# A decoder layer on one core: x is loaded into the residual rows, the query's bias is a row on TensorE, and each step has a new order

## The chip, the core and the metric

One Trainium2 chip; the kernel uses one of its cores. The metric is the time of one execution on the device in microseconds (us); the median of several runs is compared.

## What is computed

64 sequences of 64 tokens (4096 tokens of width 256, f32) pass through one decoder layer with a mixture of experts:

```python
h = layernorm(x)                       # per token
q, k = (q@fq1+b)*(q@fq2+b), (k@fk1+b)*(k@fk2+b)     # q,k,v = h@wq, h@wk, h@wv, 16 heads of 16
s = where(causal, q k^T * dk**-0.5, 0);  o = s v    # linear attention in a sequence
x = x + (o * rsqrt(mean(o*o)+eps) * norm_w) @ wo    # mean over a head
Q = layernorm(x)@Wq + bq;  K, V = ctx@Wk + bk, ctx@Wv + bv
x = x + softmax(over the heads of one token, Q K^T) V @ Wo + bo
h = rmsnorm(layernorm(x));  shared and routed experts (top 4 of 32) on h, added to x
```

(The line on `Q`, `K`, `V` is written for what matters here; Q's bias `bq` is the one that the change moves.)

## The kernel before

The 4096 tokens are 32 tiles of 128 rows. The work ahead of the experts is a software pipeline: `pipeline(eng, step)` writes out 39 steps for each engine, and step n works on tile n - lag for eight stages with lags 0 to 7: `A0` (load x, layer norm, transpose), `A1` (the fused query and key weights, the value, the scores `s_ps` and their product `o_ps`), `A2` (head norm, output projection, x + ...), `B` (second layer norm, Q projection), `T1` (the 16 x 16 scores of the second attention, softmax), `T2` (weighted values), `C1` (output projection, third norm, shared expert, router logits), `C2` (top 4, positions, scatter). So at any time eight tiles are in flight, and each engine runs its part of all eight in an order written out by hand in its `step(st)`. Semaphores (`s["..."]`) join the engines; `st.wait(name, lag)` waits for the tile of that stage. A full step is one with all stages on: steps 7 to 31.

Per step TensorE runs `w_f` x `xT` (L552, 2 x 8 matmuls of 128x128, banks QQ and KK), transposes (`flip`, L512: att, x1n, hrow, xn), projections (L517), 64 matmuls of 32x32 for the weighted values (L526, `weighted`, in three pieces of 6, 5 and 5 columns) and 64 for the scores (L537, `scores`, pieces of 4, 6 and 6), the scores of the first attention (L611, `s_ps`), `TA` (L627, L630: ctx x Wk|Wv) and the shared expert (L664). Each f32 matmul is two instructions on the engine, each with its weight load, so a count of x128 in the trace is 64 matmuls of one weight load and one multiply twice. The bias of `Wo` is a row on TensorE already (L579: `ident` x `b_x`, 128x256).

The tile buffer `x_t` has two halves. SyncE loads tile n in step n as soon as tile n - 2 has been added to its residual row (L413 to L415: `x1_ok` of A2), and `c_t` (the context, transposed) once `kv_ps` of that tile is done (L418 to L420). VectorE takes the statistics of x at the end of the step (L1082), ScalarE makes `xn` (L763) and TensorE flips it (L512). The sum x + attention goes to `resid` (L1011); its statistics follow a step later, in stage B (L954, L963), and ScalarE makes `x1n` from them at the beginning of its step (L774 to L763), ahead of `tq` and `tk` (L781, L788). VectorE adds the bias of Q while it copies Q out of PSUM into the padded `q_p` (L1107).

The second half of `resid` holds zeros at first: in steps 0 to 3 ScalarE's queue writes them over the 33.5 MB of `expert_rows` (L771, 16 transfers of 2 MB, four a step). GpSimd scatters the tokens to their experts' lists (L1278, L1285: eight indirect transfers a step, after `slot_ok`). After the pipeline, a plan is made, then 160 blocks of expert work, then the sum of each token's four results. These parts are not changed.

## Time and profile before

| | us |
|---|---|
| median of 3 runs (1137.04 to 1140.25) | 1139.55 |
| the profiled execution | 1135.34 |
| its span | 1133.7 |
| TensorE busy | 916.8 (81%) |
| TensorE weight loads, beside it | 721.7 (64%) |
| VectorE busy | 677.0 (60%) |
| ScalarE busy | 495.5 (44%) |
| GpSimd busy | 436.1 (38%) |

A page of the profile gives for each engine the time in which it executed, and for each gap in front of an instruction what ended it. A gap marked "issue" is one in which the engine waited for nothing that the profile knows. On an engine that runs its instructions in a fixed order, a gap costs time if the engine is the one that the others end up waiting for. Times within the span are from its start.

### The profile page before, as it was taken

Reading aid. Unit: us, or ns where it says so; the run is one execution under the profiler, and the core shown is the slowest. Engines: PE = TensorE matmul, PEld = TensorE weight load, DVE = VectorE, ACT = ScalarE, POOL = GpSimd, SP = SyncE. Lnnn points to the kernel's source line nnn. Section 1 sums busy time; section 2 is a strip of 40 time slices with the busy share of each in tenths; the row PEclk is TensorE's granted clock in tenths of the full one; section 3 lists DMA queues with packets and bytes.
Section 4 is the critical chain, followed back from the end, with each engine's and each line's share of the span. In section 5 each row is a group of like instructions: output and inputs, shape, how many; then the busy total and the mean of one; then the engine's idle time right before and its main releaser. Section 6 shows DMA issues by size and latency. Waiting matters only on the chain.

```text
span 1133.7 us, 38934 instructions
## 1 busy us (share of the span) xinstructions
PE 916.8 (81%) x14299; PEld 721.7 (64%) x14299; DVE 677.0 (60%) x2070; ACT 495.5 (44%) x1798; POOL 436.1 (38%) x485
## 2 busy tenths in 40 slices
PE   2767998999899998999989986754999999999300
PEld 2546676676776776767767764543888888888200
DVE  1114676777677767776787766751444444444598
ACT  1324455454554554545545443211555555555100
POOL 4000023343443533534435344561555555555200
PEclk9768999999999999999999997765999999999755
DMA  6996154311111111111111121411445455454598
GB/s 235 426 428 271 32 168 109 116 44 36 49 36 40 49 36 41 44 35 51 34 40 48 36 77 62 114 46 53 150 159 160 155 162 158 154 162 157 189 325 271
DMA packets 83092, 140.49 MB, mean 124 GB/s; under 512 B 14560, under 2 KB 67424, under 8 KB 80864
## 3 DMA queue, kind: packets, MB, share of 16 engines
q1 hardware_dynamic: 62688, 66.64, 19.6%
q0 software_dynamic: 17920, 37.84, 9.7%
q10 hardware_dynamic: 2304, 33.56, 7.0%
q8 instruction: 120, 1.97, 0.8%
q14 instruction: 60, 0.49, 0.2%
HBM read 62.29 MB, written 75.69 MB: 122 GB/s over the span
## 4 chain that ended last, share of the span: by engine, by line
PE 61%; DVE 17%; issue 8%; ACT 5%; DMA 3%; POOL 3%; ACTq 1%; DVEq 1%; SPq 0%; POOLq 0%
PE S L730 7%; PE QQ L715 6%; PE KK L715 6%; PE S L517 6%; PE QQ L552 5%; PE KK L552 5%; PE QQ L526 4%; DVE w L1220 3%; PE TB L512 3%; PE TB L664 3%; DMA x_t<-in_x 2%; PE TA L517 2%; DVE w L1077 2%; PE S L579 2%; PE S L657 2%
## 5 line engine op out<-in xcount | busy, mean ns | idle before, releaser
L1321 POOL DMA_INDIRECT results<-v_s,dcol x160 | 153.4, 959 | 135.1 <-issue 90.5
L1278 POOL DMA_INDIRECT expert_rows<-hrow,slot x128 | 123.8, 967 | 177.7 <-DVE slot L1094 139.4
L1285 POOL DMA_INDIRECT token_lists<-tid,slot x128 | 122.7, 959 | 39.0 <-issue 39.0
L1293 POOL TENSOR_TENSOR resid<-resid,y 128x256 f32<-128x256 f32 x32 | 23.1, 723 | 271.4 <-DVE y L1026 256.7
L730 PE MATMUL S<-w,v_t 128*128 x320 | 102.1, 401 | 0.2
L715 PE MATMUL QQ<-w,kblk 128*128 x320 | 83.3, 383 | 0.0
L715 PE MATMUL KK<-w,kblk 128*128 x320 | 82.9, 382 | 0.0
L526 PEld LDWEIGHTS QQ<-pr_t,v_s 32*32 32x32 f32 x4096 | 47.4, 111 | 53.2 <-issue 53.2
L1182 DVE COPY v_s<-S 128x256 f32<-128x256 f32 x160 | 68.0, 425 | 21.7 <-PE S L730 6.8
L537 PEld LDWEIGHTS KK<-w 32*32 32x32 f32 x4096 | 45.1, 107 | 55.0 <-issue 52.8
L526 PE MATMUL QQ<-pr_t,v_s 32*32 32x32 f32 x4096 | 57.4, 199 | 24.9 <-issue 19.7
L821 ACT ACTIVATE r_a<-mv_a 128x1 f32<-128x1 f32 x32 | 6.5, 203 | 156.2 <-DVE mv_a L1085 153.6
L552 PEld LDWEIGHTS QQ<-xT,w 128*128 128x128 f32 x512 | 67.9, 207 | 2.8 <-ACT xT L750 0.9
L552 PE MATMUL QQ<-xT,w 128*128 128x128 f32 x512 | 67.9, 290 | 0.5 <-ACT xT L750 0.5
L1175 DVE TENSOR_TENSOR ao<-QQ,ao 128x128 f32<-128x128 f32 x80 | 23.3, 291 | 70.4 <-ACT ao L867 69.4
L552 PE MATMUL KK<-xT,w 128*128 128x128 f32 x512 | 63.5, 278 | 0.0
L1175 DVE TENSOR_TENSOR ao<-KK,ao 128x128 f32<-128x128 f32 x80 | 23.3, 292 | 67.0 <-ACT ao L867 67.0
L552 PEld LDWEIGHTS KK<-xT,w 128*128 128x128 f32 x512 | 60.9, 195 | 0.0
L730 PEld LDWEIGHTS S<-w,v_t 128*128 128x128 f32 x320 | 47.8, 188 | 20.5 <-issue 6.0
L537 PE MATMUL KK<-w 32*32 32x32 f32 x4096 | 56.4, 196 | 5.0 <-issue 4.8
L715 PEld LDWEIGHTS KK<-w,kblk 128*128 128x128 f32 x320 | 55.2, 193 | 4.3
L715 PEld LDWEIGHTS QQ<-w,kblk 128*128 128x128 f32 x320 | 55.2, 193 | 4.2
(226 smaller groups left out, 2183.7 us busy)
## 6 DMA issues: line engine op xcount, KB each, us to landing
expert_rows<-resid ACTq DMA_DIRECT2D x16, 2048.0 KB, 26.8
soft<-expert_rows SPq DMA_DIRECT2D x160, 128.0 KB, 2.0
w<-results SPq DMA_DIRECT2D x32, 512.0 KB, 4.7
w<-in_w SPq DMA_DIRECT2D x5, 2048.0 KB
x_t<-in_x SPq DMA_DIRECT2D x32, 128.0 KB
c_t<-in_ctxT SPq DMA_DIRECT2D x32, 128.0 KB, 2.2
out<-soft SPq DMA_DIRECT2D x32, 128.0 KB, 3.5
results<-v_s,dcol POOLq DMA_INDIRECT x160
```

What stands on the lines that cost most here:

```text
L512: last = nc.tensor.transpose(bank[:, k * P:(k + 1) * P], src[:, k * P:(k + 1) * P], ident[:])
L517: last = mm(bank, lhs[:, k, :], w[:, k], start=(k == 0 and not biased), stop=(k == KC - 1))
L526: done = mm(QQ[r, c * PADW:(c + 1) * PADW], v_s[r, st.par(T2), c, :], pr_t[r, c, :], start=True, stop=True)
L537: done = mm(KK[r, c * PADW:(c + 1) * PADW], q_t[r, c].rearrange("p h t -> p (h t)"), k_t[r, c].rearrange("p h t -> p (h t)"), start=True, ...
L552: last = mm(bank[:, (f * KC + c) * P:(f * KC + c + 1) * P], w_f[:, n + f, k, c * P:(c + 1) * P], xT[:, k, :], start=(k == 0), stop=(k == K ...
L715: last = mm(bank[:, 0:D], xgT[:, st.par(1), k, :], w13[:, bass.ds(e, 1), k, :].rearrange("p o f -> p (o f)"), start=(k == 0), stop=(k == K ...
L730: mm(S[:, 2 + st.par(3), 0:D], agT[:, st.par(3), :], w2[:, bass.ds(e, 1), :].rearrange("p o d -> p (o d)"), start=True, stop=True).then_in ...
L1175: tt(ag[:, st.par(1), :], (QQ, KK)[st.par(1)][:, FF:2 * FF], sg[:, st.par(1), :], ALU.mult).then_inc(s["ag_ok"], 1)
L1182: nc.vector.tensor_copy(eo[:, st.par(3, 4), :], S[:, 2 + st.par(3), 0:D]).then_inc(s["eo_ok"], 1)
L1278: gp.indirect_dma_start(out=expert_rows_d, out_offset=bass.IndirectOffsetOnAxis(ap=slot[:, st.par(C3), k:k + 1], axis=0), in_=hrow[:, st.p ...
L1285: gp.indirect_dma_start(out=list_d, out_offset=bass.IndirectOffsetOnAxis(ap=slot[:, st.par(C3), k:k + 1], axis=0), in_=tid[:, st.par(C3), ...
L1321: gp.indirect_dma_start(out=results_d, out_offset=bass.IndirectOffsetOnAxis(ap=dcol[:, st.par(SCATTER, 8):st.par(SCATTER, 8) + 1], axis=0) ...
```

## The change

x no longer goes through a buffer: six transfers (`X_PARTS`: 1, 1, 6, 8, 8 and 8 tiles) put it straight into the rows of `resid`; the first four are issued at the start of the program and in steps 0 and 1, the last two in step 10, once the zeros have been read out (`z_in`). The statistics, `xn` and the sum read `resid`. The bias of Q becomes a third matmul of the projection, 128x256 on TensorE, and ScalarE copies Q into `q_p`. The second norm's statistics (`st_b`, `mv_b`) and `x1n` move from stage B into A2, that is from the beginning of the next step into the step of the sum; so does the copy of K and V (`kv_cp`). The head norm's `rsqrt` moves on ScalarE from the end of a step to the beginning of the next, and every engine's step is written in another order. The list tables get a buffer of their own (`lists`). The increments of `tick` (`gate`) inside the steps go.

```diff
-        x_t = sb("x_t", [P, 2, D])
+        lists = sb("lists", [P, 2, D])
...
         s = {n: sem(n) for n in names}
-        x_in = [sem("x_in0"), sem("x_in1")]
+        X_PARTS = [(0, 1), (1, 2), (2, 8), (8, 16), (16, 24), (24, 32)]
...
-            def load_tile(t, par):
-                sp.dma_start(x_t[:, par, :], x_d[bass.ds(t * P, P), :]).then_inc(x_in[par], 16)
-                sp.dma_start(c_t[:, par, :, :], ctxT_d[:, :, bass.ds(t * P, P)]).then_inc(c_in[par], 16)
+            def load_x(part):
+                a_, b_ = X_PARTS[part]
+                sp.dma_start(resid[:, a_:b_, :], x_d[a_ * P:b_ * P, :].rearrange("(t p) d -> p t d", p=P)).then_inc(x_in[part], 16)
             for t in range(2):
-                load_tile(t, t)
+                load_x(t)
+                sp.dma_start(c_t[:, t, :, :], ctxT_d[:, :, bass.ds(t * P, P)]).then_inc(c_in[t], 16)
             sp.dma_start(w_v[:], a["wvT"].rearrange("(k p) d -> p k d", p=P)).then_inc(s["w_in"], 16)
...
-                if not st.fixed or 2 <= st.n < NT:
-                    st.wait("x1_ok", A2)
-                    gate(sp, s["tick"])
-                    sp.dma_start(x_t[:, st.q, :], x_d[bass.ds(st.n * P, P), :]).then_inc(x_in[st.q], 16)
+                if st.n < 2:
+                    load_x(2 + st.n)
+                if st.n == HEAD:
+                    sp.wait_ge(z_in, 16 * FILLS)
+                    load_x(4)
+                    load_x(5)
...
                     flip(TB, x1n, "x1T_ps")
+                if st.on(C1):
+                    st.wait("s_ok", A2)
+                    mm(S[:, 2, 0:D], ident[:], b_x[:, 3, :], start=True, stop=False)
+                    st.wait("attT_ok", C1)
+                    project(S[:, 2, 0:D], attT, W_o, "Wo_ps", biased=True)
+                if st.on(A2):
...
+                    st.wait("oT_ok", A2)
+                    project(S[:, 3, 0:D], oT, w_o, "wo_ps")
...
                 if st.on(T2):
                     st.wait("prt_ok", T2)
                     st.wait("vs_ok", T2)
                     st.wait("qf_ok", A1)
                     st.wait("ao_ok", T2 + 1)
-                    gate(pe, s["tick"])
-                    weighted(st, 0, 6)
-                if st.on(C1):
-                    st.wait("s_ok", A2)
-                    mm(S[:, 2, 0:D], ident[:], b_x[:, 3, :], start=True, stop=False)
-                    st.wait("attT_ok", C1)
-                    project(S[:, 2, 0:D], attT, W_o, "Wo_ps", biased=True)
-                weighted(st, 6, 11)
-                if st.on(A2):
-                    st.wait("oT_ok", A2)
-                    project(S[:, 3, 0:D], oT, w_o, "wo_ps")
-                weighted(st, 11, NP)
+                    for c in range(NP):
+                        for j in range(4):
+                            r = slice(PADW * j, PADW * (j + 1))
+                            last = mm(QQ[r, c * PADW:(c + 1) * PADW], v_s[r, st.par(T2), c, :], pr_t[r, c, :],
+                                      start=True, stop=True)
+                    last.then_inc(s["av_ps"], 1)
...
-                    scores(st, 0, 4)
+                    scores(st, 0, 8)
...
-                scores(st, 4, 10)
-                if st.on(A2):
-                    mm(TA[:], c_t[:, st.par(A2), 1, :], W_kv[:, 1].rearrange("p n d -> p (n d)"), start=False, stop=True
-                       ).then_inc(s["kv_ps"], 1)
-                scores(st, 10, NP)
-                if st.on(C1):
-                    st.wait("h_ok", C1)
-                    st.wait("acc_ok", C2)
-                    st.wait("pk_ok", C2)
...
-                if st.on(B):
-                    st.wait("attT_ok", C1)
-                    st.wait("s_ok", A1)
-                    st.wait("x1T_ok", B)
-                    project(S[:, 1, 0:D], x1T, W_q, "Q_ps")
+                scores(st, 8, NP)
                 if st.on(A0):
                     st.wait("xn_ok", A0)
                     st.wait("qf_ok", A1)
                     st.wait("ao_ok", T2)
                     flip(QQ, xn, "xT_ps")
...
                     last.then_inc(s["o_ps"], 1)
+                if st.on(B):
+                    st.wait("attT_ok", C1)
+                    st.wait("s_ok", A1)
+                    st.wait("x1T_ok", B)
+                    mm(S[:, 1, 0:D], ident[:], b_x[:, 0, :], start=True, stop=False)
+                    project(S[:, 1, 0:D], x1T, W_q, "Q_ps", biased=True)
+                if st.on(C1):
+                    st.wait("h_ok", C1)
+                    st.wait("acc_ok", C2)
+                    st.wait("pk_ok", C2)
+                    st.wait("x1T_ok", B)
+                    flip(TB, hrow[:, st.par(C1), :], "hT_ps")
+                if st.on(A1):
+                    st.wait("osq_ok", A1)
+                    mm(S[:, 0, D:2 * D], headmask[:], osq[:], start=True, stop=True).then_inc(s["ms_ps"], 1)
                 if st.on(C1):
                     st.wait("hT_ok", C1)
...
                         act.dma_start(fill[f], zeros).then_inc(z_in, 16)
-                if st.on(B):
-                    st.wait("mv_b_ok", B)
-                    A_(r_b[:, 2:3], mv_b[:, 0:1], ACT.Identity, scale=-1.0)
-                    rsqrt((r_b[:, 0:1], r_b[:, 1:2]), mv_b[:, 1:2], eps[:, 0:1], 1.0, st, "ln_b_ok", "r_b_ok", B)
-                    normal(x1n, row(st, B), mv_b, r_b, st, "b", B)
+                if st.on(A2):
+                    st.wait("ms_ps", A2)
+                    rsqrt((osq[:], r_o[:]), S[:, 0, D:2 * D], eps[:, 0:1], 1.0 / DK, st, "ln_o_ok", "r_o_ok", A2)
...
                     last.then_inc(s["kf_ok"], 1)
+                if st.on(A0):
+                    st.wait("mv_a_ok", A0)
+                    A_(r_a[:, 2:3], mv_a[:, 0:1], ACT.Identity, scale=-1.0)
+                    rsqrt((r_a[:, 0:1], r_a[:, 1:2]), mv_a[:, 1:2], eps[:, 0:1], 1.0, st, "ln_a_ok", "r_a_ok", A0)
+                    st.wait("xT_ps", A1)
+                    normal(xn, row(st, A0), mv_a, r_a, st, "a", A0)
                 if st.on(C1):
...
-                    copy(hT[:], tiles(TB[:, 0:D]), "hT_ok")
+                if st.on(A2):
+                    st.wait("mv_b_ok", A2)
+                    A_(r_b[:, 2:3], mv_b[:, 0:1], ACT.Identity, scale=-1.0)
+                    rsqrt((r_b[:, 0:1], r_b[:, 1:2]), mv_b[:, 1:2], eps[:, 0:1], 1.0, st, "ln_b_ok", "r_b_ok", A2)
+                    st.wait("x1T_ps", B)
+                    normal(x1n, row(st, A2), mv_b, r_b, st, "b", A2)
                 if st.on(A0):
                     st.wait("xT_ps", A0)
                     copy(xT[:], tiles(QQ[:, 0:D]), "xT_ok")
+                if st.on(A1):
+                    st.wait("o_ps", A1)
+                    A_(osq[:], S[:, 0, 0:D], ACT.Square).then_inc(s["osq_ok"], 1)
...
+                    copy(hT[:], tiles(TB[:, 0:D]), "hT_ok")
+                if st.on(B):
+                    st.wait("Q_ps", B)
+                    st.wait("qt_ok", B + 2)
+                    copy(q_p[:, st.par(B), :, 0:DK], heads(S[:, 1, 0:D]), "Q_cp")
...
                     st.wait("pr_ok", T2)
                     st.wait("av_ps", T2 + 1)
                     nc.vector.transpose(pr_t[:].rearrange("p c i -> p (c i)"), pr.rearrange("p c i -> p (c i)")
                                         ).then_inc(s["prt_ok"], 1)
-                if st.on(B):
-                    st.wait("x1_ok", B)
-                    gate(v, s["tick"])
-                    nc.vector.bn_stats(st_b[:], row(st, B)).then_inc(s["st_b_ok"], 1)
-                if st.on(T1):
-                    st.wait("Q_cp", T1)
-                    st.wait("sc_ps", T1 + 1)
-                    nc.vector.transpose(q_t.rearrange("p c h t -> p h c t"), q_p[:, st.par(T1)]).then_inc(s["qt_ok"], 1)
...
-                    gate(v, s["tick"])
-                    nc.vector.bn_aggr(mv_c[:], st_c[:]).then_inc(s["mv_c_ok"], 1)
+                if st.on(A0):
+                    part = next(i for i, (a_, b_) in enumerate(X_PARTS) if a_ <= st.tile(A0) < b_)
+                    v.wait_ge(x_in[part], 16)
+                    nc.vector.bn_stats(st_a[:], row(st, A0)).then_inc(s["st_a_ok"], 1)
                 if st.on(T1):
                     st.wait("vt_ok", T1)
                     st.wait("av_ps", T1 + 2)
                     nc.vector.transpose(v_s[:, st.par(T1)].rearrange("p c i -> p (c i)"),
...
+                    st.wait("st_c_ok", C1)
+                    nc.vector.bn_aggr(mv_c[:], st_c[:]).then_inc(s["mv_c_ok"], 1)
+                if st.on(A2):
+                    st.wait("x1_ok", A2)
+                    nc.vector.bn_stats(st_b[:], row(st, A2)).then_inc(s["st_b_ok"], 1)
+                if st.on(T2):
...
-                    st.wait("Q_ps", B)
-                    st.wait("qt_ok", B + 2)
-                    tt(q_p[:, st.par(B), :, 0:DK], heads(S[:, 1, 0:D]), heads(b_x[:, 0, :]), ALU.add).then_inc(s["Q_cp"], 1)
+                if st.on(A2):
+                    st.wait("kv_ps", A2)
+                    st.wait("kt_ok", A2 + 2)
+                    st.wait("vt_ok", A2 + 2)
+                    tt(kv_p[:, :, st.par(A2), :, 0:DK], TA[:].rearrange("p (n h d) -> p n h d", n=2, h=H),
+                       b_x[:, 1:3, :].rearrange("p n (h d) -> p n h d", h=H), ALU.add).then_inc(s["kv_cp"], 1)
                 if st.on(C1):
...
```

The rest of the diff carries the same work to other places in VectorE's step: there `oT`, `q_t`, `qf`, `k_t` and `kf` now come first, the statistics of x behind the transpose of v, the causal mask before `pk`, `mx` and `scm` among the small operations of C2, and K and V's copy as the last but the router's maximum.

TensorE, one full step, from the transpose of `x1n` to the counts of the experts. Before:

```order
L512 MATMUL TB<-ident,x1n 128x128 x2
L526 MATMUL QQ<-pr_t,v_s 32x32 x24
L579 MATMUL S<-b_x,ident 128x256
L517 MATMUL S<-W_o,attT 128x256 x2
L526 MATMUL QQ<-pr_t,v_s 32x32 x20
L517 MATMUL S<-w_o,oT 128x256 x2
L526 MATMUL QQ<-pr_t,v_s 32x32 x20
L590 MATMUL TB<-w_sd,act_s 128x256
```

And in the changed kernel:

```order
L517 MATMUL TB<-ident,x1n 128x128 x2
L565 MATMUL S<-b_x,ident 128x256
L522 MATMUL S<-W_o,attT 128x256 x2
L522 MATMUL S<-w_o,oT 128x256 x2
L580 MATMUL QQ<-pr_t,v_s 32x32 x64
L586 MATMUL TB<-w_sd,act_s 128x256
```

The weighted values, which overwrite the bank QQ and so must wait for `qf`, now stand behind both projections and in one piece. The second half of the same step before:

```order
L537 MATMUL KK<-w 32x32 x24
L630 MATMUL TA<-w,c_t 128x512
L537 MATMUL KK<-w 32x32 x24
L512 MATMUL TB<-ident,hrow 128x128 x2
L517 MATMUL S<-W_q,x1T 128x256 x2
L512 MATMUL QQ<-ident,xn 128x128 x2
L657 MATMUL S<-w,vblk 32x64 x16
L664 MATMUL TB<-hT,w_sgu 128x128 x4
L517 MATMUL TB<-w_gate,hT 128x32 x2
L670 MATMUL S<-osq,headmask 128x256
```

And in the changed kernel:

```order
L531 MATMUL KK<-w 32x32 x32
L517 MATMUL QQ<-ident,xn 128x128 x2
L630 MATMUL TA<-w,c_t 128x512
L640 MATMUL S<-w,vblk 32x64 x16
L647 MATMUL S<-b_x,ident 128x256
L522 MATMUL S<-W_q,x1T 128x256 x2
L517 MATMUL TB<-ident,hrow 128x128 x2
L658 MATMUL S<-osq,headmask 128x256
L663 MATMUL TB<-hT,w_sgu 128x128 x4
L522 MATMUL TB<-w_gate,hT 128x32 x2
```

The transpose of `xn` moved ahead of the second half of `TA`, the transpose of `hrow` and the Q projection behind the product with v, and the bias row of Q is new. SyncE's queue behind the setup of the lists, before:

```order
L401 DMA token_lists<-pad_i 128x256
L415 DMA x_t<-in_x 128x256
L420 DMA c_t<-in_ctxT 128x2x128
```

And in the changed kernel:

```order
L404 DMA token_lists<-pad_i 128x256
L383 DMA resid<-in_x 128x6x256
L383 DMA resid<-in_x 128x8x256
L425 DMA c_t<-in_ctxT 128x2x128 x5
```

The context of tile 2 and of all later ones is now queued behind 14 tiles of x.

## Rows read from the trace of the kernel before

**Rows 1.** Busy time by stretch: us, then busy us (instructions) of each engine, TensorE's clock, DMA

```profile
125.23:658.86 533.63, 488.45 (x10398) 379.41 (x10397) 392.36 (x1250) 273.80 (x907) 206.40 (x221) 1.00 0.19 56
```

**Rows 2.** The waits, TensorE, 125 to 660 us: us in total, times, longest

```profile
PE QQ L512 <- ACT xn L763: 22.0, 22, 1.1
PE QQ L526 <- issue: 19.1, 29, 1.5
PE KK L537 <- issue: 3.4, 5, 0.9
```

**Rows 3.** The timeline, one full step on TensorE: start us, us, instruction, idle before it

```profile
434.05 1.95 PE L552 MATMUL QQ<-xT,w 128*128 128x128 f32 x16
...
439.81 0.61 PE L526 MATMUL QQ<-pr_t,v_s 32*32 32x32 f32 x48 [0.62 <-issue]
440.35 0.70 PE L579 MATMUL S<-b_x,ident 128*128 128x256 f32 x2
440.89 1.03 PE L517 MATMUL S<-W_o,attT 128*128 128x256 f32 x4
...
451.69 0.44 PE L512 MATMUL QQ<-ident,xn 128*128 128x128 f32 x2 [1.12 <-ACT xn L763]
...
454.51 1.95 PE L552 MATMUL QQ<-xT,w 128*128 128x128 f32 x16
```

**Rows 4.** The timeline, ScalarE and VectorE in the same step

```profile
438.10 0.60 ACT L763 ACTIVATE x1n<-resid,r_b 128x256 f32<-128x256 f32 x1
438.61 0.46 ACT L781 ACTIVATE tq<-QQ,f_b 128x256 f32<-128x256 f32 x1
439.12 0.48 DVE L992 SCALAR_TENSOR_TENSOR qf<-QQ,f_b,tq 128x256 f32<-128x256 f32 x1
...
449.83 0.18 DVE L1085 BATCH_NORM_AGGREGATE mv_a<-st_a 128x2 f32<-128x6 f32 x1
```

**Rows 5.** Groups of that step: busy us, mean ns

```profile
L526 PE MATMUL QQ<-pr_t,v_s 32*32 32x32 f32 x128 | 1.7, 195 | 0.6 <-issue 0.6
```

**Rows 6.** DMA issues at 21.7 and 57.5 us: size, us to landing

```profile
token_lists<-pad_i SPq DMA_DIRECT2D x1, 128.0 KB, 9.9
c_t<-in_ctxT SPq DMA_DIRECT2D x1, 128.0 KB, 15.2
```

**Rows 7.** The waits for x, 0 to 120 us

```profile
DVE st_a L1082 <- DMA x_t<-in_x: 14.7, 3, 6.0
```

**Rows 8.** The timeline, steps 2 to 4

```profile
51.69 0.33 SPq L415 DMA_DIRECT2D x_t<-in_x  x1
...
61.51 0.43 DVE L1082 BATCH_NORM_STATS2 st_a<-x_t 128x6 f32<-128x256 f32 x1 [6.03 <-DMA x_t<-in_x]
...
67.15 3.47 PE L552 MATMUL QQ<-xT,w 128*128 128x128 f32 x16
...
91.47 3.27 PE L552 MATMUL QQ<-xT,w 128*128 128x128 f32 x16
...
101.65 2.08 PE L627 MATMUL TA<-w,c_t 128*128 128x512 f32 x2
...
109.86 1.95 PE L552 MATMUL QQ<-xT,w 128*128 128x128 f32 x16
```

**Rows 9.** The timeline, TensorE in the last steps

```profile
683.99 0.69 PE L512 MATMUL TB<-ident,x1n 128*128 128x128 f32 x2 [4.32 <-ACT x1n L763]
...
702.15 0.69 PE L512 MATMUL TB<-ident,x1n 128*128 128x128 f32 x2 [4.80 <-ACT x1n L763]
...
708.80 1.28 PE L537 MATMUL KK<-w 32*32 32x32 f32 x128
...
722.43 2.13 PE L537 MATMUL KK<-w 32*32 32x32 f32 x128
```

**Rows 10.** The timeline, GpSimd in the last steps

```profile
741.32 0.98 POOL L1278 DMA_INDIRECT expert_rows<-hrow,slot  x1 [3.29 <-DVE slot L1094]
...
752.07 0.98 POOL L1278 DMA_INDIRECT expert_rows<-hrow,slot  x1 [0.17 <-issue]
```

More of the change, by code:

```diff
@@ L518, in project @@
                 last.then_inc(s[done], 1)
-            def weighted(st, first, last):
-                if st.on(T2):
-                    for c in range(first, last):
-                        for j in range(4):
-                            r = slice(PADW * j, PADW * (j + 1))
-                            done = mm(QQ[r, c * PADW:(c + 1) * PADW], v_s[r, st.par(T2), c, :], pr_t[r, c, :],
-                                      start=True, stop=True)
-                    if last == NP:
-                        done.then_inc(s["av_ps"], 1)
             def scores(st, first, last):
@@ L648, in step @@
                     flip(QQ, xn, "xT_ps")
+                if st.on(A2):
+                    mm(TA[:], c_t[:, st.par(A2), 1, :], W_kv[:, 1].rearrange("p n d -> p (n d)"), start=False, stop=True
+                       ).then_inc(s["kv_ps"], 1)
                 if st.on(A1):
@@ L666, in step @@
                     project(TB[:, D:D + E], hT, w_gate, "gu_ps")
-                if st.on(A1):
-                    st.wait("osq_ok", A1)
-                    mm(S[:, 0, D:2 * D], headmask[:], osq[:], start=True, stop=True).then_inc(s["ms_ps"], 1)
             pipeline(pe, step)
@@ L781, in step @@
                     A_(tq[:], tiles(QQ[:, D:2 * D]), ACT.Identity, bias=f_b2[:, 0:1], scale=DK ** -0.5).then_inc(s["tq_ok"], 1)
-                if st.on(C1):
-                    st.wait("attT_ps", C1)
-                    copy(attT[:], tiles(S[:, 1, 0:D]), "attT_ok")
                 if st.on(A1):
@@ L788, in step @@
                     A_(tk[:], tiles(KK[:, D:2 * D]), ACT.Identity, bias=f_b[:, 3:4]).then_inc(s["tk_ok"], 1)
+                if st.on(C1):
+                    st.wait("attT_ps", C1)
+                    copy(attT[:], tiles(S[:, 1, 0:D]), "attT_ok")
                 if st.on(B):
@@ L844, in step @@
                     A_(eg[:], gs[:], ACT.Exp, scale=-1.0).then_inc(s["sig_ok"], 1)
-                if st.on(A1):
-                    st.wait("ms_ps", A1)
-                    rsqrt((osq[:], r_o[:]), S[:, 0, D:2 * D], eps[:, 0:1], 1.0 / DK, st, "ln_o_ok", "r_o_ok", A1)
             pipeline(act, step)
```

174 lines of the change are left out of this document (76 added, 98 removed).

## The prediction

> **What bounds the kernel now.** I read the busy times by stretch first. From 125 to 659 us lie 26 full steps, 20.52 us each; TensorE is busy in 488.45 of 533.63 us there, at a granted clock of 1.00 (the higher level, 2.4 GHz), VectorE in 392.36 (15.1 a step), ScalarE in 273.80 (10.5) [rows 1]. So TensorE paces this half of the kernel, and what it loses is 45 us of gaps. The waits name them: 22.0 us in front of the transpose of `xn`, 19.1 us in 29 gaps in front of the weighted values, 3.4 us in five gaps inside the scores [rows 2].
>
> One full step shows both regular gaps. The weighted values start 0.62 us late at 439.81 [rows 3]. Marked "issue", but they overwrite the bank QQ, which `qf` reads until 439.60; `qf` waits for `tq`, and `tq` starts at 438.61 only because ScalarE runs the whole `x1n` chain first, although the query product began at 434.05 and takes 1.95 [rows 3, 4]. The transpose of `xn` starts 1.12 us late: the statistics of x end at 450.01, near the end of VectorE's step, and ScalarE's five operations follow [rows 3, 4]. Neither chain is long; each is placed late. The irregular gaps are 19.1 less 26 x 0.62, so 3.0, and 3.4: 6.4 us, and they lie within runs of 32x32 matmuls.
>
> **The full steps, gaps.** The new order takes both causes away. ScalarE now has only the two operations for `r_o` ahead of `tq`, which is done 2.5 us into the step (the query product ends at 1.95, `tq` takes 0.46); VectorE's `oT`, `q_t` and `qf` follow, so `qf` is done at 3.9. The weighted values stand behind both projections, at about 7.5. The statistics of x move forward to 6.3 to 7.5 us into the step, `xn` is ready at 9.2, and its transpose stands at about 13.2. These places are estimates: I laid the durations of this one step end to end in the new order on each engine. What comes nearest: `x1` (8.9) before the first attention's scores (9.6), the mask (13.2) before its product (14.6), and the copy of `hrow`'s transpose, which leaves TensorE about 0.1 idle. VectorE's last operation ends 3 us before the step does; it loses the addition of Q's bias (0.41). ScalarE gains one copy of 0.37 and is at 10.9 of 18.7. Both are covered by TensorE; without that cover each would cost what it takes. A gap costs a little more than its idle time, as groups overlap by about 0.1 at each border (the first piece begins at 439.81, lasts 0.61, and the next begins at 440.35 [rows 3]): 0.62 + 1.12 + 0.2 = 1.94 us a step.
>
> **The full steps, work.** Added: the bias row of Q, one 128x256 matmul. The same row for `Wo` takes 0.54 from start to start [rows 3]. Removed: borders between pieces. The weighted values in three pieces are busy 1.7 us [rows 5]; a run of all 64 takes 1.28 once in the last steps [rows 9], so 0.4 at best, 0.2 if the borders were overlapped anyway; 0.3 for them and 0.1 for the scores, which go from three pieces to two. The `gate` increments show no time and count nothing. The regular step is 20.46 here (434.05 to 454.51 [rows 3]); I take 20.4. 20.4 - 1.94 + 0.54 - 0.4 = 18.6, and 0.1 for `hrow`: **18.7**. Over 26 steps 486.2.
>
> **The full steps, what no longer hides.** The irregular gaps were partly absorbed by the wait for `xn`; now they count in full: 6.4 us, with one matmul of `TA` that ran 0.9 longer than its fellows 7.3. And the weighted values are one run of 128 instructions and 128 weight loads. Two such runs are in this trace, of the scores in the last steps: 1.28 and 2.13 us [rows 9], so one of them lost 0.85. Bounds: 0 and 0.85 a step, 0 and 22 us; I take 0.3, nearer to the first since 32x32 runs of the full steps lost nothing in most steps: 8 us. (The Trainium skill, "Runtime: NRT & Kernel Launch", section "Instruction fetch mechanics", says that instructions arrive in blocks of 256 and that crossing one is mostly hidden; by that rule the term is 0 and the sum 8 us lower. The two rows are on both sides of it.) The full steps: 486.2 + 7.3 + 8 = 501.5 against 533.6, **-32**.
>
> **The first steps.** Here the change costs. While ScalarE's 33.5 MB of zeros are written, a load of one tile of x (128 rows of 1 KB, eight for each of the 16 DMA engines) is issued at 51.69 and used at 61.51, and `pad_i`, as large, lands after 9.9 us; `c_t`, with 16 rows an engine, needs 15.2 [rows 6, 8]. So a row costs (15.2 - 9.9) / 8 = 0.66 to 0.7 us: rows of the loads and blocks of zeros take turns. Before, VectorE waited for x three times, 14.7 us together [rows 7]. Now tile 2 arrives with its part, 48 rows an engine, behind `pad_i`, which lands at 31.6: 31.6 + 48 x 0.69 = 65 us. From there the sum `x1`, which stands behind the statistics of x on VectorE, the first attention's scores, `TA`, the product with v and the head norm follow at half clock, about 10 us, where it was 5.6 (61.51 to 67.15 [rows 8]): step 3 starts near 75 instead of 67. Step 3 took 24.3 (67.15 to 91.47); without its wait for x (5.9) and without the half clock at which its products ran (3.47 us against 1.95 for the query product [rows 3, 8]; some 5 us over the step) it takes 13.5, and step 4 starts at 88.5. But `c_t` of tile 2, issued at about 73, stands behind the 64 rows an engine of part 3: 65 + 64 x 0.69 = 109, when the zeros end too. TensorE needed it at 101.65, 10.2 into step 4 [rows 8], 9 at full clock, and would now be ready for it at 97.5; it gets it at 110, and step 5 starts at about 110 + 8.2 (101.65 to 109.86) + 1.5 for a cold clock = 120, against 109.86 [rows 8]. Step 5 itself gains 1: **+9**. From below: no turn-taking beyond what was seen for one tile, -12 (rival 2); from above: 1 us a row, +20. The last 16 tiles are loaded in step 10, with DMA nearly idle (0.19 of its time [rows 1]): nothing.
>
> **The last steps.** Without `A1`, TensorE stands 4.32 and 4.80 us before the transpose of `x1n` in steps 33 and 34 [rows 9], at half clock afterwards. Now `x1n` is ready from the step before; what the transpose then waits for is `act_s`, about 2.3 us behind the router. That gives 2 to 2.5 and some 1.5 of clock, twice; in steps 35 and 36 the projection no longer stands behind the weighted values, 1.5 each; step 32 gains 1.6. Sum 12. At the end GpSimd needs 10.75 us a tile (741.32 to 752.07 [rows 10]), which the steps before stay above, so it takes back little: **-10**, from -3 to -16. What follows is unchanged.
>
> **Sum.** -32 + 9 - 10 = -33 on the profiled execution (span 1133.7, 1135.3 in all, 4.2 under the median): 1102.3, and for the median 1139.55 - 33 = **1107 us**. A measurement of this kernel can tell 0.3%, 3.4 us, from no change.
>
> **Rivals.**
>
> 1. *Forecast*, 0.60: its own range 1096 to 1118.
> 2. *x is not taken row by row.* If a large load passes as a few units, part 2 lands while step 1 runs. The trace speaks against it, since 8 rows took 9.9 and 16 rows 15.2 us. All three waits for x go (14.7) instead of +9 with some clock paid back: 1107 - 9 - 12 = 1086. (The Trainium skill, "DMA: Bandwidth & Descriptors", section "Queues, rings and completion order", says that an engine drains a packet of typically 9 to 17 descriptors before it switches; by that rule this case holds.) Chance 0.10.
> 3. *The long run stalls in every step* by 0.85: +14, 1121. For it: the row of 2.13. Chance 0.14.
> 4. *Another chain closes the loop* at 19.8 us a step, for instance hT's copy on ScalarE behind `osq` and the Q copy: 26 x 1.1 = 29, 1136. The slack of 3 us on VectorE and 8 on ScalarE speaks against it. Chance 0.08.
> 5. *Slower: instructions don't come fast enough.* Each of the three runs of 32x32 matmuls in a step stalls by 0.85, 2.55 in all, once TensorE has no pause left in which they arrive. Step 18.7 + 2.55 = 21.25: 2.25 a step more than I took, +58, 1165. It ends slower from about 1.6 us a step on (33 / 26 + 0.3). The present runs, with two pauses a step, lose 0.28 on average. Chance 0.08.
>
> **The numbers.** The range takes in rivals 2 and 3: 1087 to 1127. Faster: 0.60 + 0.10 + 0.14 and part of 4, 0.87; same 0.05; slower 0.08.
>
> **What would show it.** Right: steps of 18.7 us between starts of the query product, no gap before the weighted values or the transpose of `xn`; one wait for x of over 10 us ending at about 65 and one of TensorE for `c_t` to about 110; in steps 33 and 34 gaps of 2 to 2.5 us. Wrong: a regular wait named after another engine, stalls within the run of 64 in most steps, or tile 2 before 55 us.

## The result, and the profile after

The changed kernel takes 1152.99 us in the median of six runs (1146.53 to 1156.70), the kernel before 1139.07 beside it: ratio 1.013, 95% interval 1.011 to 1.015. The forecast of 1107 us, its range and its sign were wrong.

First the full steps, by stretch: us, busy us (instructions) of TensorE matmuls, weight loads, VectorE, ScalarE and GpSimd, then TensorE's granted clock, DMA's share, GB/s.

```profile
132.67:680.91 548.24, 508.53 (x10449) 403.75 (x10448) 378.17 (x1226) 284.27 (x933) 205.82 (x221) 0.93 0.17 51
601.66:619.93 18.27, 18.20 (x404) 14.79 (x404) 14.47 (x48) 10.95 (x36) 8.42 (x9) 1.00 0.13 40
172.27:196.62 24.35, 21.23 (x405) 16.65 (x404) 14.72 (x48) 10.95 (x36) 8.42 (x10) 0.86 0.37 120
```

The 26 steps take 548.24 us where they took 533.63 [rows 1]. The second row is an undisturbed step: 18.27, below the forecast's 18.7. The third is step 8 (steps are counted by the start of the query product, the first at 27.6 us), with the same work in 24.35 us at a clock of 0.86. So the work was shortened as planned, and something else was added. The waits of TensorE in these steps (us in total, times, longest) say what:

```profile
PE KK L531 <- issue: 17.1, 12, 6.8
PE QQ L580 <- issue: 15.8, 12, 3.1
PE S L607 <- issue: 4.5, 5, 1.9
PE S L640 <- issue: 0.5, 2, 0.3
PE TB L586 <- issue: 0.5, 1, 0.5
```

No engine is named any more; the 22.0 us for `xn` and the gap behind `qf` [rows 2] are gone. All 38.4 us are "issue": TensorE waited for nothing that the profile shows, and no instruction ran. The sum nearly closes: 26 x 18.27 = 475, plus 38.4, plus the clock. A mean of 0.93 over 548 us leaves out 38 us of full clock (an estimate, since TensorE also stood idle in part of that time); 475 + 38 + 38 = 551, 3 more than measured. The "busy" time holds the clock's part, so the busy column hides it: 508.5 is 20 more than before [rows 1], for less work.

The timeline of step 8, TensorE and GpSimd, shows both parts in one place:

```profile
175.11 0.95 POOL L1275 DMA_INDIRECT token_lists<-tid,slot  x1 [0.30 <-issue]
...
178.53 1.03 PE L522 MATMUL S<-w_o,oT 128*128 128x256 f32 x4
178.89 0.96 POOL L1275 DMA_INDIRECT token_lists<-tid,slot  x1 [0.30 <-issue]
179.48 1.22 PE L580 MATMUL QQ<-pr_t,v_s 32*32 32x32 f32 x121
183.80 0.47 PE L580 MATMUL QQ<-pr_t,v_s 32*32 32x32 f32 x7 [3.10 <-issue]
...
185.40 1.99 PE L607 MATMUL S<-qf,kblk 32*128 32x64 f32 x32
...
188.32 2.08 PE L622 MATMUL TA<-w,c_t 128*128 128x512 f32 x2
```

The weighted values stop after 121 of their 128 matmul instructions, for 3.1 us. Behind it the same groups run at the lower level of the clock: 1.99 and 2.08 us, against 1.12 and 1.13 in the undisturbed step. Four scatters into the token lists were issued on GpSimd in the 4.4 us ahead of the run; that was to matter.

The first steps went as forecast, and the two waits stand where the prediction put them:

```profile
62.36 0.43 DVE L991 BATCH_NORM_STATS2 st_a<-resid 128x6 f32<-128x256 f32 x1 [15.16 <-DMA resid<-in_x]
...
109.22 2.04 PE L622 MATMUL TA<-w,c_t 128*128 128x512 f32 x2 [12.41 <-DMA c_t<-in_ctxT]
115.91 1.28 PE L546 MATMUL QQ<-xT,w 128*128 128x128 f32 x10
```

Step 5 starts at 115.91 instead of 109.86 [rows 8], 6.05 later, and takes 1.4 us longer than before; step 6 starts at 132.67 instead of 125.23: +7.4. The last steps took back about 5:

```profile
708.01 0.41 PE L517 MATMUL TB<-ident,x1n 128*128 128x128 f32 x2 [1.99 <-DVE act_s L950]
...
722.13 0.41 PE L517 MATMUL TB<-ident,x1n 128*128 128x128 f32 x2 [1.98 <-DVE act_s L950]
```

GpSimd's last scatter is issued at 788.04, 107.1 behind the end of the full steps; before it was 112.2. Together: +7.4 + 14.6 - 5.1 = +17, and the spans differ by 17.6.

### The profile page after: what moved, and what is told of

The parts are those of the page before. It is cut to its first block, busy times and chain, and to the rows that moved or that the text cites. A ratio compares the mean times of both kernels' runs of the same rounds, so it can differ in the third digit from the quotient of the medians.

```text
span 1151.3 us, 38773 instructions
## 1 busy us (share of the span) xinstructions
PE 928.9 (81%) x14363; PEld 741.1 (64%) x14363; DVE 660.4 (57%) x2038; ACT 507.4 (44%) x1830; POOL 436.3 (38%) x485
## 3 DMA queue, kind: packets, MB, share of 16 engines
q8 instruction: 120, 1.97, 0.8%
## 4 chain that ended last, share of the span: by engine, by line
PE 75%; DMA 9%; issue 6%; DVE 6%; POOL 3%; ACT 0%; DVEq 0%; SPq 0%; POOLq 0%; ACTq 0%
PE S L725 7%; PE S L522 7%; PE QQ L710 6%; PE KK L710 6%; PE KK L531 5%; PE QQ L546 5%; PE TA L622 4%; PE KK L546 4%; PE QQ L580 4%; DMA c_t<-in_ctxT 3%; DMA resid<-in_x 3%; PE S L607 3%; PE TB L663 3%; PE TB L517 3%; PE TA L630 3%
## 5 line engine op out<-in xcount | busy, mean ns | idle before, releaser
L531 PEld LDWEIGHTS KK<-w 32*32 32x32 f32 x4096 | 51.5, 124 | 60.1 <-issue 57.2
L1172 DVE COPY v_s<-S 128x256 f32<-128x256 f32 x160 | 68.0, 425 | 21.7 <-PE S L725 8.6
L531 PE MATMUL KK<-w 32*32 32x32 f32 x4096 | 61.2, 212 | 19.3 <-issue 19.0
L607 PE MATMUL S<-qf,kblk 32*128 32x64 f32 x1024 | 45.0, 306 | 25.5 <-DVE resid L1009 15.6
L1103 DVE MAX8 top<-TB 128x8 f32<-128x32 f32 x32 | 6.4, 200 | 102.3 <-ACT eg L844 102.3
L622 PE MATMUL TA<-w,c_t 128*128 128x512 f32 x64 | 54.4, 945 | 12.4 <-DMA c_t<-in_ctxT 12.4
L546 PEld LDWEIGHTS QQ<-xT,w 128*128 128x128 f32 x512 | 63.2, 200 | 1.2 <-ACT xT L745 0.9
L546 PE MATMUL KK<-xT,w 128*128 128x128 f32 x512 | 62.4, 275 | 0.0
L745 ACT COPY xT<-QQ 128x256 f32<-128x256 f32 x32 | 11.9, 372 | 111.6 <-PE QQ L517 111.6
L580 PE MATMUL QQ<-pr_t,v_s 32*32 32x32 f32 x4096 | 47.8, 195 | 16.4 <-issue 15.8
L580 PEld LDWEIGHTS QQ<-pr_t,v_s 32*32 32x32 f32 x4096 | 41.3, 105 | 30.2 <-issue 29.6
```

The lines of the kernel that those rows point to most:

```text
L531: done = mm(KK[r, c * PADW:(c + 1) * PADW], q_t[r, c].rearrange("p h t -> p (h t)"), k_t[r, c].rearrange("p h t -> p (h t)"), start=True, ...
L546: last = mm(bank[:, (f * KC + c) * P:(f * KC + c + 1) * P], w_f[:, n + f, k, c * P:(c + 1) * P], xT[:, k, :], start=(k == 0), stop=(k == K ...
L580: last = mm(QQ[r, c * PADW:(c + 1) * PADW], v_s[r, st.par(T2), c, :], pr_t[r, c, :], start=True, stop=True)
L607: last = mm(S[:, j, (b * KC + c) * L:(b * KC + c + 1) * L], kblk[r, c * 2 + b].rearrange("p m l -> p (m l)"), qf[r, c, b * L:(b + 1) * L], ...
L622: mm(TA[:], c_t[:, st.par(A2), 0, :], W_kv[:, 0].rearrange("p n d -> p (n d)"), start=True, stop=False)
L1172: nc.vector.tensor_copy(eo[:, st.par(3, 4), :], S[:, 2 + st.par(3), 0:D]).then_inc(s["eo_ok"], 1)
```

## The experiments

The steps are counted from 1 here; the expectations' "steps 6 to 9" and "20 to 23" for the loads of the experts' weights are the kernel's own numbers from 0, so the 7th to 10th and the 21st to 24th. Eighteen kernels ran. This table is the map: the ratio is to the kernel before, timed on the same chip; "issue" is TensorE's idle time of that name in the 26 full steps, "clock" the granted clock there (both from the profiled execution). Of the 22.5 us before, 26 gaps of 0.62 are the wait for `qf`.

```
kernel          ratio [95%]            full steps  issue  clock
before          1                         533.6    22.5   1.00
changed         1.013 [1.011, 1.015]      548.2    38.4   0.93
e1_split        0.976 [0.970, 0.982]      516.8    13.3   0.99
e2_before_long  1.007 [1.003, 1.011]      556.9    47.3   0.90
e3_xtiles       0.999 [0.996, 1.002]      555.2    42.4   0.93
e4_split_x      0.954 [0.950, 0.958]      512.5    10.8   0.99
e5_w_split      0.956 [0.951, 0.961]      511.1    11.2   0.98
e6_s_split      0.978 [0.971, 0.984]      538.2    23.3   0.95
e7_half         0.930 [0.926, 0.935]      487.9    19.2   0.98
e8_late         0.983 [0.978, 0.989]      533.8    33.6   0.95
e9_shift        0.994 [0.991, 0.996]      550.9    39.2   0.92
e10_two         0.977 [0.975, 0.979]      526.9    26.3   0.98
e11_split_late  0.958 [0.956, 0.960]      512.8    15.2   0.99
e12_gates       0.957 [0.954, 0.961]      513.2    10.6   0.99
e13_lists_late  0.954 [0.948, 0.959]      507.4    23.9   0.98
e14_swap        0.973 [0.967, 0.978]      521.4    29.6   0.97
e15_split_lists 0.946 [0.940, 0.952]      496.4     6.2   0.99
e16_after_lists 0.976 [0.972, 0.980]      506.5    25.9   0.99
e17_best        0.940 [0.936, 0.945]      498.2     7.5   0.99
e18_before_lists 0.995 [0.993, 0.998]     530.7    18.8   0.99
```

**The long runs, put back and taken alone.** `e1_split` on the changed kernel (the scores likewise, 4, 6 and 6 around `TA`):

```diff
+                    weighted(st, 0, 6)
                 if st.on(C1):
...
                     project(S[:, 2, 0:D], attT, W_o, "Wo_ps", biased=True)
+                weighted(st, 6, 11)
                 if st.on(A2):
                     st.wait("oT_ok", A2)
                     project(S[:, 3, 0:D], oT, w_o, "wo_ps")
+                weighted(st, 11, NP)
```

> The changed kernel with the weighted values again in three pieces (6, 5, 5) around the two projections, and the scores again in three (4, 6, 6) around TA, as in the kernel before; all else stays changed. In the changed kernel's trace TensorE loses 38 us marked issue in the 26 full steps and runs 17 stretches of 3.4 to 10 us at half clock, each behind such a stall; its undisturbed steps take 18.2 us. Theory 1 (dense runs: the long runs use up instructions faster than they arrive): issue time falls to 10 us or less, no half clock left, steps of 18.3 to 18.7, total 1085 to 1100 us. Theory 2 (what counts is that TensorE has no pause left, the supply is short on the whole): stalls of 25 us or more stay and so does half clock, total 1140 to 1155. Theory 3 (the clock falls by itself in long stretches of small matmuls, stalls apart): stalls stay, half clock goes, total 1110 to 1120.

```profile
131.48:648.30 516.82, 502.51 (x10450) 394.34 (x10448) 380.88 (x1226) 286.88 (x933) 205.20 (x220) 0.99 0.18 54
609.70:628.70 19.00, 18.97 (x405) 14.96 (x404) 14.75 (x48) 11.05 (x36) 8.42 (x10) 1.00 0.12 38
```

Issue fell from 38.4 to 13.3 us and the clock came back: theory 1, though 13 is over its 10, the steps (19.0) are over its 18.7, and 0.976 (some 1112 us against 1139) is short of 1100. That total lies in theory 3's range, but theory 3 wanted the stalls to stay, and they went. The cuts cost 0.7 us a step in borders (19.00 less 18.27). Theory 2 fails: TensorE had as few pauses as in the changed kernel. The reverse, `e2_before_long`, gives the old kernel the two long runs and nothing else:

```diff
-                    weighted(st, 0, 6)
...
-                weighted(st, 6, 11)
...
-                weighted(st, 11, NP)
+                    weighted(st, 0, NP)
...
-                    scores(st, 0, 4)
+                    scores(st, 0, 8)
```

> The kernel before with the weighted values in one run behind both projections and the scores in two pieces (8, 8): the changed TensorE runs alone. Theory 1 (dense runs): stalls marked issue of 15 us or more in the full steps, half clock behind some, total 1155 to 1190 us. Theory 2 (pauses): the pause of 1.1 us before the transpose of xn is still there and instructions catch up in it; the gap before the weighted values goes, total 1120 to 1142.

```profile
PE QQ L526 <- issue: 28.5, 16, 4.9
PE KK L537 <- issue: 7.1, 9, 1.3
...
PE QQ L512 <- ACT xn L760: 1.5, 2, 1.0
```

The full steps rose by 23 us and the clock fell to 0.90, in the profiled execution; the median rose by 0.7% only (some 1147 us where the kernel before takes 1139), which is in neither theory's range. The wait for `xn` could absorb the stalls, and did (22.0 us before, 1.5 now), but not all of them. So the long runs bring stalls also into the old kernel, and theory 1 has its stalls and its half clock, but not its price.

**x tile by tile.** `e3_xtiles`, and `e4_split_x` with the pieces as well:

```diff
-                if st.n < 2:
-                    load_x(2 + st.n)
-                if st.n == HEAD:
-                    sp.wait_ge(z_in, 16 * FILLS)
-                    load_x(4)
-                    load_x(5)
+                if 1 <= st.n < NT - 1:
+                    if st.n + 1 == NT // 2:
+                        sp.wait_ge(z_in, 16 * FILLS)
+                    load_x(st.n + 1)
```

> The changed kernel with x loaded tile by tile (128 KB each, one step ahead) straight into the residual rows, in place of parts of 6 and 8 tiles. The changed kernel waited 15.6 us for x and 12.4 us for c_t, and starts step 5 at 115.9 against 109.9 before. If the parts cause this, as predicted: no wait for x above 2 us, none for c_t above 3, step 5 starts at 95 to 102, total 1135 to 1142 (the full steps keep their stalls). If the zeros alone cause it: total 1150 or more.

> Both of the two edits before on the changed kernel: pieces as before and x tile by tile. Theory 1: the two gains add, 1070 to 1088 us. Theory 2: 1125 to 1140.

In e3 step 5 starts at 89.59, 26 us before the changed kernel's: the parts cost that much, more than expected. The total gained only 1.4% (1.013 to 0.999), since the full steps took 7 us more; with the pieces it gained 2.2% (0.976 to 0.954). So with x straight into the rows, and the new order, step 5 starts 20 us earlier than before (89.59 against 109.86 [rows 8]); the parts turned that into 6 us later.

**Which run.** All with x tile by tile; e5 cuts the weighted values alone, e6 the scores alone, e7 computes half of the weighted values (`range(NP // 2)`), e10 cuts them in two, 8 and 8 around `wo`.

> x tile by tile, the weighted values in three pieces around the projections, the scores in their two long pieces. So far (ratio to the kernel before): both runs long 0.999 with 41 us of issue and 17 stretches of half clock in the full steps; both in pieces 0.954 with 13 us and 3. Theory W (the weighted run of 256 TensorE instructions in 1.3 us outruns the supply; it holds 19 of the 41 us): 0.955 to 0.965, issue below 15 us. Theory S (the scores do it as much): 0.975 to 0.985.

> x tile by tile, the scores in three pieces, the weighted values in one run. Theory W: 0.990 to 1.000, 15 to 20 us of issue still in front of the weighted values, over ten stretches of half clock. Theory S: 0.970 to 0.980.

> x tile by tile, long runs, but only the first half of the weighted values (their channels 0 to 7 of 16) is computed; the other half is left out. That saves 0.65 us a step of work, 17 us. Theory W or any theory of supply by blocks: issue falls from 41 us to below 15 and the stretches of half clock from 17 to below 5: 0.93 to 0.945. If the number of instructions does not matter: 0.98 to 0.99.

> x tile by tile, the weighted values in two pieces of 8 around the projection wo, the scores in two. Three pieces gave 0.956, one 0.999. Dense runs: two pieces halve what is used at once, so 0.955 to 0.970, with under 15 us of issue in the full steps. If the run had to be cut by two projections: 0.98 to 0.99.

Cutting the weighted values does all that cutting both does (0.956, 0.954). But cutting the scores alone gave 0.978, inside theory S's range and not theory W's (0.990 or more), with 11.2 us left in the weighted run: the scores' run that follows counts too. In e7, which leaves out half of the result, no stall is left in the weighted run, and the half clock nearly goes (0.98); its issue time of 19.2 us stayed above the 15 expected. Two pieces leave 12.9 us of stalls in the weighted values and 0.977, off both expectations: one projection between is not enough.

**What holds the instructions up.** `e8_late` moved the loads of the first experts' weights; `e9_shift` put 32 small matmuls ahead of the first step:

```diff
-                if st.fixed and HEAD - EXPERT_LOADS <= st.n < HEAD:
-                    load_experts((st.n - HEAD + EXPERT_LOADS) * (E // EXPERT_LOADS))
+                if 20 <= st.n < 20 + EXPERT_LOADS:
+                    load_experts((st.n - 20) * (E // EXPERT_LOADS))
```

```diff
+            for _ in range(32):
+                mm(TA[:, 0:32], ident[:], ident[:, 0:32], start=True, stop=True)
             pipeline(pe, step)
```

> x tile by tile, long runs, and the four loads of the first experts' weights (2 MB each) moved from steps 6 to 9 to steps 20 to 23. In the kernels with long runs, the steps from 150 to 290 us take 24 us, the later ones 20.8. Theory C (these transfers delay the instruction blocks): the slow steps move to 400 to 500 us, the early ones fall to 21 or less, total within 0.5% of 0.999. Theory N (they have nothing to do with it): the early steps stay at 23 to 25 us.

> x tile by tile, long runs, and 32 small matmuls (128 TensorE instructions with their weight loads) into a free bank once, ahead of the first step, so that the same program lies 128 instructions further on in the 16 KB blocks (256 instructions of 64 bytes) in which it is fetched. Without them the weighted run stalled in steps 8, 9, 11, 12, 14, 17, 21, 24, 26 and 28, in nearly the same steps in four kernels. Theory A (where the border of a block falls decides): other steps stall now, at most four of these ten again. Theory B (the step decides, by other transfers): at least seven of these ten stall again. Total under both 0.98 to 1.01.

In e8 the mean of steps 8 to 12 fell from 24.2 to 22.1 us, but steps 20 to 24 hardly changed (20.6, then 20.3) and the total gained 1.6%: neither theory. e9 parted two kinds of stall. I counted TensorE's records (matmuls, weight loads and its sequencer's) from the start in both traces. The stalls of about 0.9 us or more that stand exactly at one remainder modulo 256 (193) came in steps 6, 7, 12, 13, 15, 16, 22, 25, 29, 30 and 31 in e3, and in 13, 18, 19, 23, 24 and 31 in e9: they follow the program's place. The stalls within the weighted run, which stand at no such border, did not move: 8, 9, 11, 12, 14, 21 and 26 again, seven of ten, as theory B said. And steps 6 and 7, in which GpSimd scatters nothing yet, had no stall there in any kernel with the long run. Hence the last set, whose theory D took the scatters to hold up the fetch of instructions: GpSimd waits for the scores before it scatters the four columns of token numbers (e14 puts these ahead of the rows instead).

```diff
                     enter_rows(st, range(TOPK))
+                    st.wait("sc_ps", T1 - 1)
                     enter(st, range(TOPK))
```

> x tile by tile, long runs (0.999), and GpSimd waits for the next step's scores before the four scatters into the token lists (512 writes of 4 bytes), which up to now were issued in the 4.7 us ahead of the weighted run. Theory D (these scatters hold up the fetch of TensorE's instructions when the long run needs them): stalls in the weighted run fall from 19 us to below 5, steps near 18.5, total 0.925 to 0.955. Theory E (the fetch is too slow for a run of 256 by itself): as before, 0.99 to 1.00.

> x tile by tile, long runs (0.999), and the four list scatters ahead of the four scatters of rows (512 writes of 1 KB), so that the rows are issued just ahead of the weighted run. If only the small writes hold up the fetch: 0.95 to 0.97. If any scatter does: 0.99 to 1.01. Theory E: 0.99 to 1.00.

> The weighted values in three pieces, x tile by tile (0.956), and the list scatters behind the scores. Theory D: the 11 us of issue fall to below 6, total 0.940 to 0.952. Theory E: 0.953 to 0.960.

> The changed kernel (1.013) with nothing but the list scatters behind the scores. Theory D: the full steps lose most of their stalls and half clock, 18.5 to 19 us each, total 0.955 to 0.980, near the forecast. Theory E: 1.005 to 1.015.

`e16_after_lists` is the changed kernel with this one line. Its full steps, and all its waits there:

```profile
132.51:639.01 506.50, 479.66 (x10449) 387.46 (x10448) 374.97 (x1226) 284.28 (x933) 203.63 (x218) 0.99 0.20 55
```

```profile
PE KK L531 <- issue: 22.1, 23, 3.7
PE S L607 <- issue: 2.5, 4, 0.9
PE S L640 <- issue: 0.8, 3, 0.3
PE QQ L580 <- issue: 0.5, 1, 0.5
```

One step of it on the timeline:

```profile
322.99 1.29 PE L580 MATMUL QQ<-pr_t,v_s 32*32 32x32 f32 x128
...
327.07 0.44 PE L531 MATMUL KK<-w 32*32 32x32 f32 x28 [0.63 <-issue]
...
328.50 0.75 PE L531 MATMUL KK<-w 32*32 32x32 f32 x64
...
329.54 0.96 POOL L1275 DMA_INDIRECT token_lists<-tid,slot  x1 [8.36 <-PE KK L531]
```

The stalls in the weighted run went from 15.8 to 0.5 us, the full steps from 548.2 to 506.5 (19.5 each, over the 18.5 to 19 expected), and the ratio from 1.013 to 0.976, at the upper end of what theory D gave. The forecast for the full steps was 501.5. Theory E is out. What is left stands in the scores (22.1 us, a little more than before), mostly near 1 us each and with little loss of clock; cutting the weighted run removes most of these too, since e15 has 2.6 us there. e13 agrees: 3.5 us in the weighted run (expected below 5), 0.954. e14 fell between its two cases (0.973, 12.6 us in the weighted run): the rows ahead of the run do harm too, but less, or in fewer steps.

**Two kinds of stall.** The scatters' effect came as theory D said, but its reason, a fetch held up, does not fit the traces. The transfers that start in the stall of step 8 above, from 180.7 to 183.8 us:

```profile
DMA packets 0, 0.00 MB, mean 0 GB/s; under 512 B 0, under 2 KB 0, under 8 KB 0
```

And the instruction packets from 176 to 184 us:

```profile
q8 instruction: 1, 0.02, 1.1%
```

No packet starts in this stall, neither instructions nor scatter. The one instruction packet ahead of it began at 178.46 and took 1.44 us (1.1% of 16 engines' 8 us); the next began at 185.86, after TensorE had gone on. In step 26 the last packet to end before TensorE went on had ended 13.5 us earlier, and the one then under way ended afterwards. A stall at a border looks otherwise. In step 15:

```profile
346.94 0.52 PE L531 MATMUL KK<-w 32*32 32x32 f32 x36
348.60 0.44 PE L531 MATMUL KK<-w 32*32 32x32 f32 x28 [1.15 <-issue]
```

The packet that started between 345.5 and 345.6 us:

```profile
q8 instruction: 1, 0.02, 91.4%
```

It took 1.46 us (91.4% of 16 engines' 0.1 us), to 347.0, and TensorE went on 1.6 us later. So it was in all stalls of 0.9 us or more at a border (the remainder 193) of the changed kernel: 1.0 to 1.6 us behind a packet's end, once 2.6. The two kinds, in us of the 26 full steps (by the same count of records):

```
kernel           x         weighted run  list scatters  at a border  elsewhere
changed          in parts  whole         ahead of it        21.8       16.7
e1_split         in parts  cut           ahead of it         1.6       11.6
e16_after_lists  in parts  whole         late               25.4        0.5
e3_xtiles        by tile   whole         ahead of it        16.2       26.1
e4_split_x       by tile   cut           ahead of it         1.0        9.7
e13_lists_late   by tile   whole         late               21.8        2.2
e15_split_lists  by tile   cut           late                6.2        0.0
```

Late scatters end the stalls away from borders and leave those at borders; shorter runs end most of those at borders and some of the others.

> The kernel before with nothing but the list scatters behind the scores. It lost 6.4 us in irregular gaps of the full steps, and its regular steps are set by two waits. If the scatters matter only where TensorE uses instructions fast, as in the changed kernel's runs: 0.990 to 1.000. If they also stretch the regular step: 0.97 to 0.98.

> Weighted values in three pieces, x tile by tile, late list scatters (0.946), and the loads of the first experts moved from steps 6 to 9 to steps 20 to 23. In e15 one step (the ninth) took 25 us, all others 18.7 to 19.4. If these loads cause it: step 9 falls below 20 and one of 20 to 23 rises by up to 6, total 0.940 to 0.948. If not: step 9 stays at 25.

The same line in the kernel before brings 0.5%: there two waits set the step. e17 moves the experts' loads in e15, whose step 9 took 25.07 us, with one stall of 3.6 in the weighted values:

```profile
107.46:605.68 498.22, 489.78 (x10449) 388.41 (x10448) 372.42 (x1226) 286.89 (x933) 203.72 (x218) 0.99 0.23 59
163.99:182.67 18.68, 18.65 (x404) 14.86 (x404) 14.33 (x48) 11.05 (x36) 8.46 (x10) 1.00 0.22 47
410.86:435.83 24.97, 21.79 (x404) 16.64 (x404) 14.69 (x48) 11.05 (x36) 8.97 (x11) 0.86 0.54 135
```

Step 9 now takes 18.68 and a stall of 3.2 us, at a border as the other was, turns up in step 22, where the loads went. In both the instruction packet began only 0.7 to 1.1 us after TensorE had stopped, so in these two steps, as far as one profiled execution of each kernel shows, the loads hold the fetch up, and moving them does not save it. The full steps are no shorter than e15's 496.4, so the difference of the ratios, whose intervals overlap, is not claimed. At 0.940 (1073.7 us against 1141.5) it is the fastest that computes everything, by the ratios 7% below the changed kernel. Two runs on side questions:

> As the kernel with the weighted values in three pieces and x tile by tile (0.956), with the loads of the first experts moved to steps 20 to 23. With long runs this brought 1.6%, of which these loads explained only part. If it works through the stalls: 0.945 to 0.952, steps 8 to 11 at 20 us instead of 22. If it was a matter of chance or place: 0.954 to 0.960.

> Pieces as before and x tile by tile (0.954), with the six semaphore increments a step put back that the change took from TensorE (2) and VectorE (4). Predicted to cost nothing: 0.952 to 0.957. If they cost 50 ns each on TensorE: 0.957 to 0.960.

e11 gave 0.958: without the late lists, moving the loads brings nothing to cut runs. e12, with the six `gate` increments put back, gave 0.957, where its two expectations meet, at full steps of 513.2 against 512.5: the increments cost nothing that can be told, as predicted.

## Why the prediction was wrong

- **The step that failed** is "The full steps, what no longer hides": 7.3 us of irregular gaps and 8 for the single run, 15 in all. Measured: 38.4 us of idle time, and about 38 more through the clock, for which the sum had no term in the full steps. With the old pieces (e1) 13.3 us of it stay, with the scatters moved (e16) 25.9, and the clock is back at 0.99 in both. Rival 3 had named the long run, with 0.85 a step as its worst; two things were missing. The price came from two runs in the last steps, where other places and other traffic hold; and nothing was asked about what GpSimd sends just ahead of the place that the run was moved to; of the 16.7 us of stalls away from borders, 0.5 were left once it went later (e16). In the kernel before, the same scatters ran just ahead of a piece of 48 instructions, not of 128.
- **Rival 5** had the sign and nearly the size of the step (21.25; measured 548.24 / 26 = 21.09), at a chance of 0.08. The size is luck: it wanted 0.85 us in each of three runs of every step, and the clock, which is half of the loss, was not in it. Its supply of instructions is right for the stalls at borders, 21.8 us of 38.4. Its blame on the lost pauses is not: e1 has none and is fast; e2 keeps the order that gave one of them, before the transpose of `xn`, and stalls. What counts is how many instructions are wanted in a short time, and whether scatters are sent just ahead.
- **The gaps and the work of a full step** were right and a little cautious: 18.27 for 18.7. Borders between pieces are worth more than I took: 0.7 us a step by e1, not 0.4. Q's bias row costs 0.53 from start to start, as taken. No wait after another engine appeared, so rival 4 is out.
- **The first steps**: +7.4 for +9, with x at 62.4 (65 forecast), c_t at 109.2 (110), step 5 at 115.9 (120). The nearness is in part luck: step 5 started 4 us earlier than forecast, but it took 1.4 us longer than before where 1 less was forecast. Rival 2 is out: the rows do take turns. From 32.4 us, where `pad_i` lands (10.2 us after its issue at 22.20), to 62.4 us, 48 rows an engine arrived, 0.63 us each; from 40.98 to 41.60 us, 16 rows of x and 16 blocks of zeros start, one of each for an engine. The Trainium skill ("DMA: Bandwidth & Descriptors", section "Queues, rings and completion order") says that an engine drains a packet of typically 9 to 17 descriptors before it switches; this trace does not agree.
- **The last steps**: -5.1 for -10. The two transposes wait 2.0 us for `act_s`, as forecast, but GpSimd, which paces the end, took part of it back: its scatters follow each other 10.1 to 12 us a tile there.

## What to carry to other kernels

A dense run of small matmuls is also a burst of instructions: 128 matmul and 128 weight-load instructions in 1.29 us. Before joining such runs, look at what is sent just ahead of the new place, scattered writes above all, and price a stall with the slower clock behind it. When stalls say "issue", see first whether they stand at one remainder of 256 instructions, just behind an instruction packet: those are the fetch, the others are not. Then move the neighbouring transfers before undoing the change: one wait on GpSimd gave back 3.7%; with the run cut in three and x by tile as well it was 6.6% (e15).

## What the hardware showed that I had not expected

- **TensorE's instructions come by DMA, in blocks of 16 KB, and a run can outrun them.** The page of the changed kernel lists them:

```profile
q8 instruction: 120, 1.97, 0.8%
```

  1.97 MB in 120 packets is 16 KB each, for 28,726 matmuls and weight loads and 2142 records of TensorE's sequencer, one packet for every 257. The Trainium skill ("Runtime: NRT & Kernel Launch", section "Instruction fetch mechanics") says that blocks hold 256 instructions and that crossing into the next is mostly hidden. The spacing of 256 agrees with e9; "mostly hidden" holds for e15 (6.2 us in 26 steps), less for the changed kernel, whose stalls at borders are 21.8 us.
- **Scattered writes ahead of a dense run can stop it, and the trace speaks against late instructions as the reason.** Four scatters of 128 values of 4 bytes, moved by some 11 us, took 15.3 us of stalls out of one run (e16). That the cause lies in the place of the scatters is shown; how they stop TensorE is not. The stalls stand at no border, no packet starts in that of step 8, and they end anywhere from 0.7 to 13.5 us behind an instruction packet. They come when much of the run is through, at 97 to 126 of its 128 matmul instructions in the changed kernel, wherever the run lies in the stream. Each time here is of an execution whose span and clock were recorded; whether the recording has a part in these stalls, no run shows.
- **Stalls in the weighted run were followed by half clock, those at borders not always.** The undisturbed step has the long run at clock 1.00. In the changed kernel all eight steps with a stall of 0.9 us or more in the weighted run (8, 9, 11, 14, 17, 21, 24, 26) have a stretch at the lower level behind it; of the eleven such stalls at borders, mostly in the scores, six have one. In e16, where 25.4 of 25.9 us stand at borders, the granted clock is 0.99.
- e8's gain of 1.6% with long runs stays unexplained: only 2 us a step in five early steps can be pointed to.
